# A state-space kernel whose weights run a tile ahead, and whose tail prepares the attention

### Which function is being tuned?

```python
def step(h, inp):                       # layer 0, mixer: scanned along the sequence
    dA = jnp.exp(dt_t * A)[:, :, None, None]
    h = dA * h + dt_t[:, :, None, None] * x_t[..., None] * B_t[:, None, None, :]
    y_t = jnp.einsum('bhpn,bn->bhp', h, C_t) + D_param[None, :, None] * x_t
...
y = (y - mu) * jax.lax.rsqrt(var + LN_EPS) * ln_gamma + ln_beta
y = jax.nn.sigmoid(y @ W_gate.T + b_gate) * y
...
x = x + mixer + experts                 # end of layer 0
xn = _layernorm(x, axis=-1)             # the second norm
logits = xn @ gate_w.T + gate_b; top1 = jnp.argmax(logits, -1)     # layer 1, experts
q, k, v = (xn @ Wq + bq, xn @ Wk + bk, xn @ Wv + bv)               # 16 heads of 8, windows of 32
attn = softmax(where(band, q k^T * scale, -1e9)); a = attn @ v @ Wo + bo
```

### What was edited?

Weights, masks and products of the state-space phase run one step earlier; three of the seven states come after the first tiles; the order within a step changes. VectorE normalises images 4 to 7 of the second norm. The preparation of the attention's first image moves from `attention_phase` into the last steps of `ssm_phase`, and `place_rows` behind the second set. Tiles that now live across both phases lie in memory that is shared with dead ones (`core.early`, the layer-0 expert weights).

```diff
+        BC_FREE, FIRST_STATES = 3, 4
+        STATES = (4, 5, 5, 7)
...
+        ROOT1, NORM1 = ADD + 1, ADD + 2
+        ON_POOL = 4
+        NORM1_AT = {4: NT + 1, 5: NT + 4, 6: NT + 8, 7: NT + 11}
+        TURN1_AT = {0: 21, 1: 25, 2: 29, 3: NT + 1, 4: NT + 5, 5: NT + 9, 6: NT + 11, 7: NT + 12}
+        ROUTE_AT = {0: 23, 1: 27, 2: 31, 3: NT + 3, 4: NT + 7, 5: NT + 10, 6: NT + 12, 7: NT + 13}
+        LOGITS_AT = {0: 24, 1: 28, 2: NT, 3: NT + 4, 4: NT + 8, 5: NT + 10, 6: NT + 12, 7: NT + 13}
+        STEPS = range(-2, NT + 14)
...
                     if (n := due(i, ROOT1)) is not None:
                         root1(n)
-                    if 0 <= i - NORM1 < NT:
+                    if 0 <= i - NORM1 < TILES * ON_POOL:
                         normalise1(i - NORM1)
+                    if i == NT + 1:
+                        pool.wait_ge(s.y_mm, NT)
+                        nc.gpsimd.memset(a.v_heads[0].rearrange("p b g c -> p (b g c)"), 0.0).then_inc(a.s.v_clear, 1)
+                    if NT + 2 <= i < NT + 2 + TILES:
+                        pool.wait_ge(core.params1_in, core.params1_count)
+                        pool.wait_ge(a.s.q_rows_done, 1)
+                        spread_queries(nc, a, 0, i - NT - 2)
+                    if i == NT + 2 + TILES:
+                        pool.wait_ge(a.s.k_rows_done, 1)
+                        spread_keys(nc, a, 0)
+                pool.wait_ge(s.rstd1_done, BATCH)
+                pool.wait_ge(a.s.q_done, TILES)
+                pool.wait_ge(a.s.k_done, 1)
+                pool.wait_ge(a.s.v_clear, 1)
+                pool.wait_ge(a.s.v_turned_done, 1)
+                for h in range(GROUPS):
+                    wait(pool, a.s.v_done, h)
+                    place_values(nc, a, 0, h)
 
...
-                    pe.wait_ge(s.state_done, CHUNKS - 1)
+                    pe.wait_ge(s.state_done, STATES[t] if t < TILES else CHUNKS - 1)
...
-                    if i + 1 < NT:
-                        products(i + 1)
+                    if i + 2 < NT:
+                        products(i + 2)
...
                         if (p := pair_due(i, OUT + half)) is not None:
                             out(p, half)
-                    if (n := due(i, TURN1)) is not None:
+                    if (n := due_of(i, ROUTE_AT)) is not None:
+                        route(n)
+                    if (n := due_of(i, TURN1_AT)) is not None:
                         turn1(n)
-                    if (n := due(i, ROUTE)) is not None:
-                        route(n)
+                    if i == NT + 1:
+                        pe.wait_ge(core.params1_in, core.params1_count)
+                        pe.wait_ge(s.bc_done, NT)
+                        nc.tensor.matmul(ps_bc, a.wq, core.xnT[:, 0:SEQ], start=True, stop=True).then_inc(a.s.q_mm, 1)
+                    if i == NT + 2:
+                        pe.wait_ge(a.s.q_rows_done, 1)
+                        nc.tensor.matmul(ps_bc, a.wk, core.xnT[:, 0:SEQ], start=True, stop=True).then_inc(a.s.k_mm, 1)
+                    if i == NT + 3:
+                        pe.wait_ge(a.s.k_rows_done, 1)
+                        nc.tensor.matmul(ps_bc, a.wv, core.xnT[:, 0:SEQ], start=True, stop=True).then_inc(a.s.v_mm, 1)
 
             @block.scalar
...
-                    if i + 1 < NT:
-                        exponentials(i + 1)
...
+                    if i + 2 < NT:
+                        exponentials(i + 2)
+                    if (n := due_of(i, TURN1_AT)) is not None:
                         act.wait_ge(s.turned1, n + 1)
...
+                    if i == NT + 1:
+                        act.wait_ge(s.y_mm, NT)
+                        act.wait_ge(s.x_d_done, NT)
+                        act.wait_ge(core.params1_in, core.params1_count)
+                        act.wait_ge(a.s.q_mm, 1)
+                        nc.scalar.activation(a.q_rows, ps_bc, ACT.Identity, bias=a.bq).then_inc(a.s.q_rows_done, 1)
+                    if i == NT + 2:
+                        act.wait_ge(a.s.k_mm, 1)
+                        nc.scalar.activation(a.k_rows, ps_bc, ACT.Identity, bias=a.bk).then_inc(a.s.k_rows_done, 1)
 
             @block.vector
...
+                def normalise1(n):
+                    dve.wait_ge(s.rstd1_done, n + 1)
+                    dve.wait_ge(s.mv1_done, TILES * (n + 1))
+                    wait(dve, s.norm1_done, TILES * n)
+                    for c in range(TILES):
+                        tile = n * TILES + c
+                        nc.vector.tensor_scalar(core.xn2[:, tile, 0:P], core.x[:, tile * P:(tile + 1) * P], mean_var1[:, n % 2, c, 0:1],
+                                                rstd1[:, n % 2, c:c + 1], ALU.subtract, ALU.mult).then_inc(s.norm1_done, 1)
...
+                for c in range(FIRST_STATES):
                     next_state(c)
                 for i in STEPS:
-                    if 0 <= i < NT:
-                        weigh(i)
+                    if 0 <= i + 1 < NT:
+                        weigh(i + 1)
+                    if (n := due(i, ADD)) is not None:
+                        add(n)
                     if 0 <= i - FINISH < NT:
                         carry(i - FINISH)
                     if 0 <= i - NORMALISE < NT:
                         normalise(i - NORMALISE)
-                    if i + 1 < NT:
-                        mask(i + 1)
+                    if i + 2 < NT:
+                        mask(i + 2)
+                    if 0 <= i < CHUNKS - 1 - FIRST_STATES:
+                        next_state(FIRST_STATES + i)
+                    if i == CHUNKS - 1 - FIRST_STATES:
+                        halves_of()
                     if (p := pair_due(i, APPLY)) is not None:
                         apply_gate(p)
                     if 0 <= i - FINISH < NT:
...
                     if (n := due(i, ADD)) is not None:
-                        add(n)
                         moments1(n)
...
+                    if (n := due_of(i, LOGITS_AT)) is not None:
                         logits_of(n)
+                    if (n := due_of(i, NORM1_AT)) is not None:
+                        normalise1(n)
+                    if i == NT + 1:
+                        dve.wait_ge(s.y_mm, NT)
+                        dve.wait_ge(core.params1_in, core.params1_count)
+                        for u in range(2):
+                            nc.vector.memset(a.k_pairs[:, u, :, 0:WIN], 0.0).then_inc(a.s.edges_clear, 1)
+                            nc.vector.memset(a.k_pairs[:, u, :, WIN + SEQ:], 0.0).then_inc(a.s.edges_clear, 1)
+                    if i == NT + 2:
+                        nc.vector.tensor_copy(a.query_row[:, :], a.one_hot).then_inc(a.s.mask_ready, 1)
+                        nc.vector.tensor_copy(a.outside[:, :], a.band).then_inc(a.s.mask_ready, 1)
+                    if i == NT + 4:
+                        dve.wait_ge(a.s.v_mm, 1)
+                        nc.vector.transpose(a.v_turned.rearrange("p b g d -> p (b g d)"), ps_bc).then_inc(a.s.v_turned_done, 1)
+                        dve.wait_ge(a.s.v_clear, 1)
+                        nc.vector.tensor_copy(a.v_heads[0][:, :, :, WIN:AUG],
+                                              a.same_head.unsqueeze(1).unsqueeze(1).to_broadcast([P, BLOCKS, GROUPS, GROUPS])).then_inc(a.s.ones_set, 1)
+                    if i == NT + 5:
+                        nc.vector.memset(a.probs[:, :, :, :].rearrange("p a u k -> p (a u k)"), 0.0).then_inc(a.s.probs_clear, 1)
 
```

`spread_queries`, `spread_keys` and `place_values` become functions of the module with their operations unchanged; in `attention_phase` `queries`, `keys` and `values` wait and call them for images 1 to 7:

```diff
-                pool.wait_ge(core.params1_in, core.params1_count)
-                spread_queries(0)
-                spread_keys(0)
-                pool.wait_ge(s.v_clear, 1)
-                place_values(0)
-                pool.wait_ge(s.v_done, GROUPS)
...
-                pool.wait_ge(places.placed, 1)
                 for n in range(1, BATCH):
-                    spread_queries(n)
-                    spread_keys(n)
+                    queries(n)
+                    keys(n)
+                    if n == 1:
+                        pool.wait_ge(places.placed, 1)
...
-                    place_values(n)
+                    values(n)
...
-                project(0, 0)
-                project(0, 1)
-                count_places(nc, core, pe, places, ps_out)
-                project(0, 2)
...
+                    if z == 1:
+                        count_places(nc, core, pe, places, ps_out)
...
-                keep_queries(0)
-                keep_keys(0)
...
                 choose_places(nc, core, dve, places, logits, top8)
-                dve.wait_ge(core.params1_in, core.params1_count)
-                nc.vector.tensor_copy(query_row[:, :], one_hot).then_inc(s.mask_ready, 1)
-                nc.vector.tensor_copy(outside[:, :], band).then_inc(s.mask_ready, 1)
-                for u in range(2):
-                    nc.vector.memset(k_pairs[:, u, :, 0:WIN], 0.0).then_inc(s.edges_clear, 1)
-                    nc.vector.memset(k_pairs[:, u, :, WIN + SEQ:], 0.0).then_inc(s.edges_clear, 1)
```

(94 more changed lines are left out.)

43 lines of the change are left out of this document (11 added, 32 removed).

### What did one profiled run look like?

One profiled execution on the slowest core, in us unless ns is written; L12 is line 12 of the kernel. 1 busy time (PEld: TensorE's weight loads), 2 busy tenths in 40 slices (PEclk: granted clock), 3 DMA queues, 4 the chain that ended last, 5 costly groups with the idle time before them and its releaser, 6 DMA issues. The chain is left out here.

```text
span 802.9 us, 21330 instructions
## 1 busy us (share of the span) xinstructions
PE 669.1 (83%) x7907; PEld 511.1 (64%) x7907; DVE 508.5 (63%) x1472; ACT 435.5 (54%) x1278; POOL 334.3 (42%) x417
## 2 busy tenths in 40 slices
PE   0889999979997799999965877776875999849995
PEld 0447777664655567787843655555664688639995
DVE  2466665628796758878737767687784476425663
ACT  0463546436664658878513767777773444314442
POOL 1000100001233355778665646665570177634453
PEclk9999999999999559999968989899987799969998
DMA  7186765575001212221000000000003700028662
GB/s 230 41 175 119 155 151 108 107 190 156 1 0 41 81 53 78 74 65 41 2 0 0 18 20 17 19 17 19 10 13 119 200 27 27 33 73 243 173 173 59
DMA packets 50358, 62.83 MB, mean 78 GB/s; under 512 B 5566, under 2 KB 30400, under 8 KB 50128
## 3 DMA queue, kind: packets, MB, share of 16 engines
q1 hardware_dynamic: 46960, 55.10, 26.7%
q0 software_dynamic: 3296, 6.37, 2.4%
HBM read 49.50 MB, written 12.40 MB: 77 GB/s over the span
## 5 line engine op out<-in xcount | busy, mean ns | idle before, releaser
L1402 ACT ACTIVATE at_probs<-banks,at_least 128x96 f32<-128x96 f32 (+1 forms) x512 | 123.2, 382 | 53.9 <-DVE at_least L1442 24.5
L210 PEld LDWEIGHTS banks<-w,f_gated 128*128 128x128 f32 x576 | 73.0, 192 | 26.3 <-issue 24.1
L199 PE MATMUL banks<-xnT,w 128*128 128x512 f32 x144 | 76.1, 627 | 2.6 <-ACT f_gated L303 2.6
L210 PE MATMUL banks<-w,f_gated 128*128 128x128 f32 x576 | 73.2, 275 | 0.0
L1352 PE MATMUL banks<-at_v_heads,at_probsT 128*32 128x36 f32 x2944 | 40.0, 212 | 36.7 <-DVE at_attended L1459 18.7
L1352 PEld LDWEIGHTS banks<-at_v_heads,at_probsT 128*32 128x32 f32 x2944 | 35.1, 120 | 54.2 <-issue 44.7
L705 POOL TENSOR_TENSOR late<-x_tokens,w_end 128x256 f32<-128x256 f32 x32 | 18.9, 616 | 119.7 <-ACT x_tokens L677 119.4
L303 ACT ACTIVATE f_hidden<-banks 128x512 f32<-128x512 f32 x64 | 37.8, 598 | 54.9 <-PE banks L199 54.5
L984 ACT ACTIVATE ss_decays<-ss_cum_spread,minus_cum 128x64 f32<-128x64 f32 x256 | 64.2, 340 | 5.9 <-DVE ss_weights L1038 5.9
L1323 PE MATMUL banks<-at_k_pairs,at_q_heads 64*128 64x192 f32 x512 | 63.8, 378 | 1.4 <-POOL at_k_pairs L1250 1.4
L1449 DVE STREAM_TRANSPOSE at_probsT<-at_probs 128x768 f32<-128x768 f32 x64 | 61.9, 967 | 4.1 <-ACT at_probs L1402 4.1
(11 more groups left out here) (243 smaller groups left out, 1555.5 us busy)
## 6 DMA issues: line engine op xcount, KB each, us to landing
late<-gates_by_expert SPq DMA_DIRECT2D x14, 1024.0 KB, 13.7
expert_up<-in_w_up SPq DMA_DIRECT2D x39, 258.0 KB
ss_cum_spread<-cum_rows SPq DMA_DIRECT2D x64, 128.0 KB, 2.9
sorted_x<-zeros SPq DMA_DIRECT2D x1, 2574.0 KB, 16.2
sorted_rows<-zeros SPq DMA_DIRECT2D x1, 2496.0 KB, 22.2
expert_x<-sorted_x SPq DMA_DIRECT2D x9, 264.0 KB, 6.6
e_residual<-sorted_rows SPq DMA_DIRECT2D x9, 256.0 KB, 3.2
x<-in_x SPq DMA_DIRECT2D x8, 256.0 KB, 7.2
```

Of the source, the lines that this page charges most:

```text
L199: nc.tensor.matmul(ps_up[(n * UPS + m) % 4][:, :], w_up[:, m * P:(m + 1) * P], core.xnT[:, n * SEQ:(n + 1) * SEQ], start=True, stop=True). ...
L210: last = nc.tensor.matmul(ps_down[n % 2][:, c * P:(c + 1) * P], held[:, c * P:(c + 1) * P], w_down[:, m * P:(m + 1) * P], start=(m == 0 an ...
L1402: last = nc.scalar.activation(probs[:, z % PROBS, u, g * KEYS + lo:g * KEYS + hi], ps_score(z)[:, g // 2, u, g % 2, lo:hi], ACT.Exp, bias= ...
```

### What were the times without the change?

| | before |
|---|---|
| time, median of 3 runs (lowest, highest) | 811.98 us (801.74, 816.03) |
| profiled execution, its own time | 804.79 us |
| its span | 802.9 us |
| mean granted TensorE clock | 0.903 of full |
| busy PE, DVE, ACT, POOL | 669.1, 508.5, 435.5, 334.3 us |

### Did it help?

The edit cost 1.8% of the run time.

The changed kernel takes 821.39 us (median of 10 runs) against 810.56 us before; the ratio is 1.0175, with a 95% interval of 1.013 to 1.0221. It is slower, by some 14 us by that ratio. The ratio compares the means of the executions that lie within 1.5% of their kernel's fastest, which leaves out the three slowest of the kernel before; over all executions the means differ by 11 us. The profiled execution has a span of 817.5 us (before 802.9) and a mean granted TensorE clock of 0.895 (before 0.903). One reservation holds for all that follows: the same kernel is granted a different mean clock from execution to execution. The kernel before was seen between 798 us at a clock of 0.907 and 817 us at 0.884.

What follows compares the result with a forecast made beforehand. TensorE was taken to bound the state-space steady state, with the larger gain at the seam. 4 + 2 + 4 + 8 = 18 us, perhaps 3 more from the clock: 21 us off 804.8 to 812 gives 788 us, range 776 to 801.

Steps and rivals of the forecast that it cites:

- Weights a tile ahead return about 4 us in the walk: State-space steady state: TensorE's loads waited 4.7 us for the head weights; weights a tile ahead return about 4 us.
- The start wins 2 us with four states: State-space phase's start: first head products load behind four states, not seven; 3 us counted, part taken back, 2 us summed.
- VectorE's rows end the second norm 4 us sooner: Seam before the attention: with VectorE normalising rows beside GpSimd, the second norm ends about 4 us sooner.
- The first exponential can follow the last maximum by 3 us, 14 us less: Seam: projection, spreading and clearing hidden in the tail, places behind two score sets; the 17.4 us gap loses 14 us.
- The places come back with 5.75 us, since ScalarE has two sets queued: Inside the attention: places stall VectorE 8.75 us, ScalarE's two queued sets cover about 3; 5.75 come back, 8 us remain.
- Perhaps 3 us from a fuller clock: Where gaps close, the full TensorE clock perhaps gives 3 us more, beyond the 18 us sum.
- the three parts of the seam: Between state-space phase and attention: second norm 4 us sooner, first exponential 14 us earlier, places giving back 5.75 us.
- The counter-case of the forecast: Tail's preparation queues ahead of the last norm, places stall in full, clock falls: 816 us; slower was given 0.04.

### Why was the prediction wrong?

The forecast was 788 us, faster by 2.7% or so; measured were 821.39 us, slower by 1.75%.

**The main cause is the new order on ScalarE, in the walk of the tiles.** The change lets ScalarE make a tile's decays after the gate's tanh. The tanh waits for gate products that TensorE issues behind the tile's own products; so the decays are late, VectorE waits for them before it weighs (24.8 us in all), and its later work for the previous tile waits behind that. Moving the decays ahead of the tanh, and nothing else, took that wait from 24.8 to 2.4 us and the ratio to before from 1.0175 (1.013 to 1.0221) to 1.0077 (1.0034 to 1.012). That is about 8 of the 14 us lost, give or take some 5, as the two ratios were measured in different rounds. A pair of tiles (the gate takes two at a time) went from 8.83 us at a granted clock of 0.90 to 7.94 at 0.94; before it was 7.80 at 0.97. The same order alone, put into the kernel before, cost 7.7% (874.5 us against 812.32).

A second cause is the tail that prepares the attention, with the places put late: with the whole walk put back and only these left, the kernel took 811.93 us, 1.0103 of before (1.0043 to 1.0162), about 8 us. In the profiles the walk lost more, 13.2 us against 6.8 for what lies between the walk and the end of the first image; by the kernel's times the two can't be ranked.

That the queues of ScalarE and VectorE go strictly in order is what the Trainium skill states (PSUM — Partial Sum Buffer, "Engine vs sequencer instructions"); by that rule one late operation holds all behind it, and the trace agrees: in all ten waits for which the view names no releaser the weights start 0.09 us after the decays of their tile end, and the next tile work only behind them.

The steps of the forecast, one by one:

- *Weights a tile ahead return about 4 us in the walk.* Failed, and most of all: the walk grew by 13.2 us in the profiles, from 117.5 to 130.7. The step took TensorE's wait for the weights (4.7 us) as the whole question and did not follow the decays, which the weights need, through ScalarE's new order, which it put at nothing. Even with the decays first on ScalarE, the change's walk put into the kernel before gave a ratio of 1.0025 (0.9981 to 1.0068): no gain.
- *The start wins 2 us with four states.* Held: 2.1 us.
- *VectorE's rows end the second norm 4 us sooner.* Failed: the stretch from the last head products to the last maximum grew from 31.2 to 40.7 us. The rows themselves are no loss: with the preparation taken out of the tail the stretch was 29.8 us, 1.4 less than before, of the 4 forecast. With it, four rows took 3.53 us beside GpSimd's spreading instead of 1.10, and VectorE's clearing and copying stood ahead of additions that TensorE waited for. The Trainium skill (SBUF — State Buffer, "Who interferes with whom") says that a tensor_scalar on VectorE can need the pair of ports that it shares with GpSimd, and that whichever starts second then waits out the other. The trace agrees as far as 1.10 against 3.53 us goes; the rule itself was not tested apart.
- *The first exponential can follow the last maximum by 3 us, 14 us less.* Held: 3.5 us, 13.9 less. But the preparation did not vanish into idle time: moved back to the head of the attention, it gave 10.9 us before the last maximum and took 8.8 behind it, and the kernel, at 823.22 us, gained nothing.
- *The places come back with 5.75 us, since ScalarE has two sets queued.* Mis-sized: the first image took 11.2 us longer. ScalarE had one set of 1.96 us, and then idled for 8.98. With the places ahead of the sets again the first exponential came 8.7 us later and the image won 11.7: putting them late was a loss of 3 in the profiles, too little to show in the kernel's time (821.79 us).
- *Perhaps 3 us from a fuller clock.* Wrong way: the forecast gave no row for it, and the mean granted clock went from 0.903 to 0.895 in the profiles.

So the three parts of the seam (second norm, first exponential, places), which were to give 12 us, cost 6.8 in the traces (9.5 - 13.9 + 11.2). The counter-case of the forecast, preparation ahead of the last norm and places stalling in full, at 816 us, is what happened there; the walk was not in it, and slower than before had been given a chance of 0.04.

What stays open: with the decays put ahead of the turned rows as well, the wait for the weights went too and the pairs took 7.3 to 8.3 us where the full clock was granted, yet the kernel took 824.33 us (ratio 1.0166) and won nothing. In its profile TensorE stood at the half clock from 296 to 320 us and, at 0.53, from 380 to 408 us. Why the clock rose late there was not found, and so it is open how much of the loss in the walk is the wait and how much the clock. In the change's own walk the clock was seen to rise at 297 us and, with the preparation moved back, at 322 us; with the walk of before it rose at 300 to 302 us, in both profiles.

### What carries over to other kernels?

An operation made earlier on one engine is only as early as its inputs: follow the queue of the engine that makes them, and ask of every operation put in front of it what that one waits for. An idle engine in a phase's tail is free only while its queue holds nothing on the path; preparation put ahead of the last additions and rows delayed them by a little more than it saved (10.9 against 8.8 us). Before a long serial block is moved into a pipeline, count the sets that the next engine still holds at that moment, not the buffers that it could hold.

### What did the runs show of the hardware?

- One kernel's executions spread by 2.1% together with the granted clock: before, 798.25 us at 0.907 and 815.41 us at 0.888. TensorE can stand at 1.2 GHz (granted 0.50) while the profile shows it busy without a gap: with the decays first on ScalarE, 32.00 of 32.00 us from 264 to 296 and 24.00 of 24.00 from 296 to 320 us, after a stretch from 256 to 264 us in which it was busy 6.21 of 8.00 us.
- Some 24 us more at the half clock lengthened the change's own walk by 2.8 us only: the execution that stayed at half until 322 us took 133.5 us, the one that left it at 297 us took 130.7. The two differ in the clock afterwards as well (0.97 and 0.90 over fourteen tiles in the middle), so this is no price of the half clock by itself.
- VectorE's normalisation of a row of 128x128 took 0.28 us alone and 0.88 us beside GpSimd's spreading (1.10 and 3.53 us for four); GpSimd needs 0.78 us for it (3.91 us for five).
